# A perceiver block on one core: the first batch's set-up rearranged, value tiles issued in two steps

### What is the reference?

```python
def _L0_xattn_ref(Q, K, Wq, bq, Wk, bk, Wv, bv, Wo, bo, g0, b0, g1, b1):
    H = 16
    Qp = Q @ Wq + bq
    Kp = K @ Wk + bk
    Vp = Kp @ Wv + bv
    # split into 16 heads of width 16
    scores = jnp.einsum('bhqd,bhkd->bhqk', Qh, Kh) / math.sqrt(dh)
    attn = jax.nn.softmax(scores, axis=-1)
    Oh = Qh + jnp.einsum('bhqk,bhkd->bhqd', attn, Vh)
    O = Oh.transpose(0, 2, 1, 3).reshape(B, Sq, D)
    O = _layernorm(O, g0, b0)
    O = O + jax.nn.gelu(O @ Wo + bo, approximate=False)
    return _layernorm(O, g1, b1)
...
x = x + _L0_xattn_ref(_layernorm(x), ctx_1024, ...)
x = x + _L0_attn_ref(_layernorm(x), ...)
return x + _L0_ffn_ref(_layernorm(x), ...)
```

### What was edited?

- `x` is loaded first of all; the loads of the weights signal on semaphores of their own.
- In the first batch the query projection moves up, the four steps that split the queries stand between key units, and ScalarE instead of SyncE issues the writes and the reads of the query parts.
- The token queries come from transposing the projected queries, with one scaled add that also adds the bias row; before, they were projected a second time with four-pass f32 products.
- The set-up block goes in among the key units of the second half.
- `kst` becomes two tiles; the set-up's scratch now shares memory with the second of them instead of with the value tiles. The second half's stacked reads wait for the end of the set-up; the fills of the value tiles move to the start.
- In every batch a value tile is issued in two steps ("w", "v"), with at most one "b" unit after each; before, up to two "b" units followed a whole tile. The step "m", which transposes the row maxima, moves from after tile 10 to after tile 11.

```diff
@@ -161,9 +161,7 @@
         cxT = [ab(f"cxT_part{n}", [P, KD, SK + SK % 2], F32R) for n in range(2)]
         kp = [ab(f"kp{n}", [P, KD, SK], BF16) for n in range(3)]
         res = ab("res", [P, RR, CH * P])
-        kst = ab("kst", [KR, H, SK], BF16)
-        qst = ab("qst", [KR, H, T], BF16)
-        qb = ab("qb", [QR, H, SQ], BF16)
+        kst = [ab("kst0", [KR, HG, SK], BF16)]
 
         setup = ExitStack()
 
@@ -175,8 +173,12 @@
         wv_sb = setup_sb("wv_sb", [P, KD, D])
         wkT = setup_sb("wkT", [P, KD, D])
         qf = setup_sb("qf", [P, KD, T])
+        qr = setup_sb("qr", [P, KD, T])
         qp = [setup_sb(f"qp{n}", [P, KD, T], BF16) for n in range(3)]
         setup.close()
+        kst.append(ab("kst1", [KR, HG, SK], BF16))
+        qst = ab("qst", [KR, H, T], BF16)
+        qb = ab("qb", [QR, H, SQ], BF16)
         vaug = ab("vaug", [P, KT, H, VW])
         osb = ab("osb", [P, H // 4 * P])
         prob = ab("prob", [P, RP, CH * P])
...
@@ -933,15 +938,16 @@
 
         def value_order():
 
-            order, w = [("v", 0), ("o", 0)], 0
+            order, w = [("w", 0), ("v", 0), ("o", 0)], 0
             for t in range(1, KT):
-                order.append(("v", t))
-                while w < min(UG, (UG * t + KT - 7) // (KT - 6)):
-                    order.append(("b", w))
-                    w += 1
-                if t == KT - 4:
-                    order.append(("p", 0))
-                if t == KT - 3:
+                for step, kind in ((2 * t, "w"), (2 * t + 1, "v")):
+                    order.append((kind, t))
+                    if w < min(UG, step * 3 // 4):
+                        order.append(("b", w))
+                        w += 1
+                        if w == UG:
+                            order.append(("p", 0))
+                if t == KT - 2:
                     order.append(("m", 0))
             return order
 
@@ -982,9 +988,12 @@
             return ([] if first else between_batches()) + value_order() + score_order(0, True)
 
 
-        FIRST_ORDER = proj_order()
-        for unit_, step in ((("k", 0), "turn x"), (("k", 1), "queries"), (("k", NC - 1), "parts")):
-            FIRST_ORDER.insert(FIRST_ORDER.index(unit_) + 1, (step, 0))
+        FIRST_ORDER = ([("t", n) for n in range(2 * KD)] + [("turn x", 0), ("k", 0), ("queries", 0)]
+                       + [("t", n) for n in range(2 * KD, 3 * KD)] + [("parts", 0), ("k", 1), ("parts", 1)]
+                       + [("t", n) for n in range(3 * KD, 4 * KD)] + [("parts", 2), ("k", 2), ("parts", 3), ("k", 3)]
+                       + [("q write", 0), ("turn q", 0), ("turn w", 0), ("k", 4), ("k", 5), ("wkv", 0), ("q read", 0),
+                          ("k", 6), ("k", 7)])
+        assert NC == 4
 
         TAIL_ORDER = []
...
         @block.sync
         def _(sp):
+            sp.dma_start(x_sb[:, :, :], x.rearrange("b s d -> (b s) d").rearrange("(t p) d -> p t d", p=P)
+                         ).then_inc(l_x, 16)
             sp.dma_start(wk_sb[:, :, :], Wk.rearrange("(k p) n -> p k n", p=P)).then_inc(l_wk, 16)
             sp.dma_start(bkc[:, :], bk.rearrange("(k p) -> p k", p=P), allow_slow_non_contiguous=True).then_inc(l_wk, 16)
-            sp.dma_start(x_sb[:, :, :], x.rearrange("b s d -> (b s) d").rearrange("(t p) d -> p t d", p=P)
-                         ).then_inc(l_x, 16)
-            for dst, src in ((wq_sb, Wq), (wv_sb, Wv), (wo_sb, Wo)):
-                sp.dma_start(dst[:, :, :], src.rearrange("(k p) n -> p k n", p=P)).then_inc(l_w, 16)
-            sp.dma_start(bqc[:, :], bq.rearrange("(k p) -> p k", p=P), allow_slow_non_contiguous=True).then_inc(l_w, 16)
-
+            sp.dma_start(wq_sb[:, :, :], Wq.rearrange("(k p) n -> p k n", p=P)).then_inc(l_wq, 16)
+            sp.dma_start(bqc[:, :], bq.rearrange("(k p) -> p k", p=P), allow_slow_non_contiguous=True).then_inc(l_wq, 16)
+            sp.dma_start(wv_sb[:, :, :], Wv.rearrange("(k p) n -> p k n", p=P)).then_inc(l_wv, 16)
+
+            def key_ones(g, n):
+                sp.dma_start(kst[g][QR:KR, n:HG, :], kst[0][QR:KR, 0:1, :].broadcast_to([KR - QR, HG - n, SK])
+                             ).then_inc(l_kones[g], 16)
 
             sp.wait_ge(s_kones, 1)
-            sp.dma_start(kst[QR:KR, 1:H, :], kst[QR:KR, 0:1, :].broadcast_to([KR - QR, H - 1, SK])
-                         ).then_inc(l_kones, 16)
-            for n, vec in enumerate((bq, bv, bo, g0, b0, g1, b1)):
-                sp.dma_start(rows[:, n, :], vec.rearrange("(a n) -> a n", a=1).broadcast_to([P, D])
+            key_ones(0, 1)
+            for n, vec in enumerate((bv, bo, g0, b0, g1, b1)):
+                sp.dma_start(rows[:, n + 1, :], vec.rearrange("(a n) -> a n", a=1).broadcast_to([P, D])
                              ).then_inc(l_rows, 16)
+            sp.dma_start(wo_sb[:, :, :], Wo.rearrange("(k p) n -> p k n", p=P)).then_inc(l_wo, 16)
             sp.dma_start(wqk[:, 0, :], w_q).then_inc(l_small, 16)
             sp.dma_start(wqk[:, 1, :], w_k).then_inc(l_small, 16)
...
@@ -1046,21 +1058,19 @@
                     sp.wait_ge(s_pv, i * UB - (1 - g) * UG)
                 for a in range(2):
                     for slot, part in enumerate((0, 0, 0, 1, 1, 2)):
-                        sp.dma_start(kst[slot:QR:6, g * HG + a * 4:g * HG + a * 4 + 4, :],
+                        sp.dma_start(kst[g][slot:QR:6, a * 4:a * 4 + 4, :],
                                      k_scr[part, g * P + a * 64:g * P + a * 64 + 64, :].rearrange("(h d) n -> d h n", d=DH)
                                      ).then_inc(l_kst[2 * g + a], 16)
 
 
-            sp.wait_ge(s_qparts, 1)
-            for n in range(3):
-                sp.dma_start(q_scr[n].rearrange("(k p) t -> p k t", p=P), qp[n][:, :, :]).then_inc(l_qw, 16)
             write_keys(0, 0, True)
-            sp.wait_ge(l_qw, 48)
-            for slot, part in enumerate((0, 1, 2, 0, 1, 0)):
-                sp.dma_start(qst[slot:QR:6, :, :],
-                             q_scr[part].rearrange("(h d) t -> d h t", d=DH)).then_inc(l_qst, 16)
             stack_keys(0, 0, True)
             write_keys(0, 1, True)
+
+            sp.wait_ge(s_wk2, 1)
+            sp.wait_ge(s_qtp, 2)
+            sp.wait_ge(l_qw, 48)
+            key_ones(1, 0)
             stack_keys(0, 1, True)
             with nc.Fori(1, NB, engines=(ET.SP,)) as i:
...
@@ -1080,9 +1090,11 @@
                 pool.affine_select(out=m[:, :], in_=m[:, :], compare_op=ALU.not_equal, fill=1.0, base=0,
                                    pattern=[[-1, P]], channel_multiplier=1).then_inc(s_const, 1)
             pool.wait_ge(s_const, 4)
-            pool.memset(kst[QR:KR, 0, :], 1.0).then_inc(s_kones, 1)
+            pool.memset(kst[0][QR:KR, 0, :], 1.0).then_inc(s_kones, 1)
             pool.wait_ge(s_kones, 1)
             pool.wait_ge(s_half, 1)
+            pool.memset(vaug[:, :, :, DH:VW], 1.0).then_inc(s_ones, 1)
+            pool.memset(osb[:, :], 0.0).then_inc(s_ones, 1)
             pool_pow(pool, 1, range(NT))
 
             pool.wait_ge(s_pow, 1)
@@ -1107,9 +1119,6 @@
                     pool.wait_ge(l_qst, 96)
                     pool.wait_ge(s_k3, NKP)
                     batch_queries(0)
-                    pool.wait_ge(s_qt, 3)
-                    pool.memset(vaug[:, :, :, DH:VW], 1.0).then_inc(s_ones, 1)
-                    pool.memset(osb[:, :], 0.0).then_inc(s_ones, 1)
                     pool.wait_ge(s_ones, 2)
                 for t in range(KT):
...
@@ -1157,6 +1166,27 @@
                             act.wait_ge(s_qps, m + 1)
                             act.activation(qf[:, m, :], bk_[:, :], ACT.Identity, bias=bqs[:, m:m + 1],
                                            scale=DH ** -0.5).then_inc(s_qf, 1)
+                    elif kind == "q write":
+                        act.wait_ge(s_qparts, 1)
+                        for part in range(3):
+                            act.dma_start(q_scr[part].rearrange("(k p) t -> p k t", p=P), qp[part][:, :, :]
+                                          ).then_inc(l_qw, 16)
+                    elif kind == "q read":
+                        act.wait_ge(l_qw, 48)
+                        for slot, part in enumerate((0, 1, 2, 0, 1, 0)):
+                            act.dma_start(qst[slot:QR:6, :, :], q_scr[part].rearrange("(h d) t -> d h t", d=DH)
+                                          ).then_inc(l_qst, 16)
+                    elif kind == "turn w":
+                        for m in range(KD):
+                            act.wait_ge(s_wtr, m + 1)
+                            act.activation(wkT[:, m, :], bank[m][:, 0:D], ACT.Copy).then_inc(s_wT, 1)
+                        act.activation(wqkT[:, :, :, :].rearrange("p a k q -> p (a k q)"),
+                                       bank[1][:, D:D + 2 * KD * QD], ACT.Copy).then_inc(s_smallc, 1)
+                        act.activation(b1c[:, :], bank[1][:, D + P:D + P + E_ * FT], ACT.Copy).then_inc(s_smallc, 1)
+                    elif kind == "wkv":
```

(204 more changed lines are left out.)

### What did one profiled run look like?

The page is one execution under the profiler, slowest core; times in us unless marked ns, Lnnn a source line. Parts: engine busy times, 40 slices in busy tenths (PEclk is TensorE's granted clock), DMA queues, the critical chain, the costliest instruction groups (busy, mean ns, idle before and its releaser), DMA issues.

```text
span 660.3 us, 15335 instructions
## 1 busy us (share of the span) xinstructions
PE 581.6 (88%) x5429; PEld 402.7 (61%) x5429; DVE 339.3 (51%) x736; ACT 302.8 (46%) x578; POOL 175.9 (27%) x241
## 2 busy tenths in 40 slices
PE   3867999999999999999999999999998455499997
PEld 2654667567666766766676676667666324256665
DVE  3645663665565376556636655663661656322221
ACT  2412665555565555556555555655555121022222
POOL 2224322502332250233225023313540100400111
PEclk9966999999999999999999999999999575589999
DMA  9688637815863781586378158607820910268882
GB/s 226 137 238 220 136 109 201 216 29 191 210 145 99 199 211 37 187 213 147 99 197 220 31 183 214 149 0 198 214 52 1 267 53 0 77 226 288 293 294 80
DMA packets 67446, 103.77 MB, mean 157 GB/s; under 512 B 7616, under 2 KB 46257, under 8 KB 67424
## 3 DMA queue, kind: packets, MB, share of 16 engines
q1 hardware_dynamic: 53312, 88.79, 50.5%
q10 hardware_dynamic: 13296, 13.12, 6.7%
q0 software_dynamic: 816, 1.58, 0.7%
HBM read 77.86 MB, written 25.59 MB: 157 GB/s over the span
## 4 chain that ended last, share of the span: by engine, by line
PE 70%; DVE 10%; DMA 6%; issue 5%; ACT 3%; SPq 2%; POOL 2%; DVEq 0%; POOLq 0%; ACTq 0%
PE bank L1369 15%; PE bank L1324 9%; PE bank L1286 9%; PE bank L1353 9%; PE bank L1299 8%; PE bank L723 5%; PE bank L742 4%; PE bank L1302 3%; PE bank L1268 2%; DMA kst<-k_parts 2%; DVE cxT_part L1463 2%; DMA x_sb<-in_x 1%; DVE mx L1487 1%; POOL kp L1104 1%; DVE res L1474 1%
## 5 line engine op out<-in xcount | busy, mean ns | idle before, releaser
L1487 DVE TENSOR_REDUCE mx<-bank 128x1 f32<-128x512 f32 x192 | 126.6, 688 | 65.7 <-PE bank L1324 65.2
L1193 ACT ACTIVATE prob<-bank 128x512 f32<-128x512 f32 (+1 forms) x208 | 123.2, 594 | 61.8 <-PE bank L1353 61.1
L1369 PE MATMUL bank<-prob,vaug 128*34 128x128 f32 (+1 forms) x1664 | 123.3, 275 | 0.0
L1104 POOL TENSOR_TENSOR kp<-res,kp 128x512 bf16<-128x512 f32 x64 | 59.3, 926 | 177.1 <-DVE kp L1481 175.9
L1286 PE MATMUL bank<-cxT_part,wk_part 128*128 128x512 f32 (+1 forms) x384 | 93.9, 383 | 2.9 <-DVE res L1474 2.9
L1202 ACT ACTIVATE res<-bank 128x512 f32<-128x512 f32 (+1 forms) x104 | 61.2, 597 | 71.6 <-PE bank L1302 54.6
L1369 PEld LDWEIGHTS bank<-prob,vaug 128*34 128x34 f32 (+1 forms) x1664 | 84.8, 111 | 11.7 <-issue 0.7
L1353 PEld LDWEIGHTS bank<-qst,kst 99*128 99x128 bf16 (+1 forms) x1664 | 61.0, 100 | 47.4 <-issue 30.4
L1120 POOL TENSOR_TENSOR vaug<-res 128x256 f32<-128x256 f32 (+1 forms) x104 | 75.3, 734 | 54.2 <-ACT res L1202 54.2
L1299 PE MATMUL bank<-wkv_parts,cxT_part 128*128 128x512 f32 (+1 forms) x208 | 87.5, 445 | 2.0 <-DVE qtok L1543 2.0
L1474 DVE SCALAR_TENSOR_TENSOR res<-bank,bkc,kp 128x512 f32<-128x512 f32 x64 | 40.5, 633 | 92.1 <-ACT kp L1178 92.1
(11 more groups left out here) (183 smaller groups left out, 530.8 us busy)
## 6 DMA issues: line engine op xcount, KB each, us to landing
kst<-k_parts SPq DMA_DIRECT2D x192, 200.1 KB, 5.2
w_sb<-in_L_ffn_W SPq DMA_DIRECT2D x18, 1024.0 KB, 5.9
cx<-in_ctx ACTq DMA_DIRECT2D x24, 512.0 KB, 4.4
k_parts<-kp SPq DMA_DIRECT2D x48, 256.0 KB, 4.6
k_parts<-kp SPq DMA_DIRECT2D x48, 144.2 KB, 4.2
qst<-q_parts SPq DMA_DIRECT2D x6, 256.0 KB, 4.9
a_slots<-empty SPq DMA_DIRECT2D x1, 1419.0 KB, 12.3
x_slots<-empty SPq DMA_DIRECT2D x1, 1408.0 KB, 6.2
```

What stands on the lines that cost most here:

```text
L1104: pool.tensor_tensor(kp[2][:, g, c * CH * P:c * CH * P + w], res[:, k % RR, 0:w], kp[1][:, g, c * CH * P:c * CH * P + w], ALU.subtract).th ...
L1193: act.activation(prob[0:rows_, n % RP, :], bkS[n % 2][0:rows_, :], ACT.Exp).then_inc(s_exp, 1)
L1369: mm = pe.matmul(bkO[r:r + 2 * VW, (jj // 2) * P:(jj // 2 + 1) * P], vaug[0:keys(t), t, 2 * jj:2 * jj + 2, :].rearrange("p h v -> p (h v)" ...
L1487: dve.tensor_reduce(mx[:, g * NPJ + j, c:c + 1], bkX[n % 2][:, :], AX.X, ALU.max).then_inc(s_mx, 1)
```

### How fast was the old version?

| | before |
|---|---|
| time, median of 3 runs | 663.28 us (661.97 to 663.65) |
| profiled execution, own time | 662.42 us |
| profiled execution, span | 660.3 us |
| TensorE (PE) busy in the span | 581.6 us, 88% |
| VectorE (DVE) busy | 339.3 us, 51% |
| ScalarE (ACT) busy | 302.8 us, 46% |
| GpSimd (POOL) busy | 175.9 us, 27% |
| mean granted TensorE clock | 0.937 of full speed |
| TensorE share of the chain that ended last | 70% |

### What did the forecast say?

The first row-maximum unit, waiting for stacked keys, was taken to set the first batch's pace, with TensorE nearly full behind it. 663.3 minus 5 us, with zero for value tiles and maxima, gave 658.3 us, range 652 to 663.

### Did it help?

Run time went up by 3.4%.

The changed kernel takes 685.88 us (median of 4 runs, 684.67 to 687.83) against 663.29 us: ratio 1.0338, 95% interval 1.0308 to 1.0368. It is slower by 3.4%.

A forecast was written before the change was run, and what follows sets the result against it.

The forecast's parts named there:

- the later transposition of the maxima: Behind the first batch: moving the maxima step can cost a few tenths per batch; booked at zero.
- the two-step value tiles: Behind the first batch: can win at most about 1.6 us of row-maximum units' waits for VectorE; booked at zero.
- way to the other side: Query reads land late, maxima step exposes ScalarE's copy by 0.5 us in eight batches: about 664 us; slower given 0.12.
- The first row-maximum unit: First batch: starts at 51 us instead of 56.12, 5 us earlier, as key reads leave the queue behind query reads.
- The keys: First batch: SyncE's stacked key reads no longer stand behind 4.95 us of query-read issues, which gives part back.
- The second bound: First batch: the query copy, its reads issued by ScalarE after the set-up, may hold the first row-maximum unit at about 52 us.

### Why was the prediction wrong?

**The main cause.** The new order of the value stage makes the whole loss. The change took the kernel from 663.29 to 685.88 us. That order alone, put into the kernel before, took 685.50 us; with the old order put back into the changed kernel, it took 663.29 us. The order costs time in two places: in each of the seven later batches TensorE goes over more often between value matmuls and row-maximum matmuls (1.33 us) and waits for a copy behind the later transposition of the maxima (about 0.6 us), and in the first batch its clock stays at the lower level (some 8 us, an estimate). The forecast booked nothing for either.

- **The step that failed: the two-step value tiles, at most 1.6 us to win and zero booked.** The forecast took TensorE's recorded waits for VectorE at the row-maximum units, 1.6 us over seven batches, as the only thing that the interleaving could move. It read these waits wrongly: all seven (0.23 us each) stand among the scores and not in the value stage, and they are the same after the change. And it did not price a change-over between two kinds of matmul, which shows as busy time of the matmuls and as no wait of theirs. There were seven groups of row-maximum units per batch and there are thirteen now. From the transposition of the outputs to that of the maxima a batch takes 13.31 us with ten value tiles before and 15.34 us with eleven after; less 0.70 us for the extra tile that is 1.33 us more, or 0.22 us net for each of the six added change-overs. A tile with two units shows the price itself: 1.46 us with the pair behind the tile, 1.77 us with two single units, 0.31 us for one more change-over. Six times that, less the 0.55 us per batch that the old pairs lost, mostly waiting for VectorE ahead of their second unit, is 1.31 us. With the tiles split but the units in pairs, the tile took 1.45 us and the kernel 667.11: the number of change-overs counts, not the split.
- **The later transposition of the maxima: the sign was right, the size too small.** The forecast allowed a few tenths per batch, half a microsecond in its way to the other side, and booked zero. A batch is 1.95 us longer in all (57.91 and 59.86 us), so about 0.6 us comes behind the maxima step: the first score unit waits for ScalarE's copy of the maxima and takes 0.67 us instead of 0.34. Moving that step back did not win it: TensorE then waited 0.8 us per batch for VectorE, because the last row-maximum unit itself comes later, inside tile 9 and not behind tile 7. Seven times 1.95 us is 13.7 us; the stretch from the first to the last score unit grew by 12.8, as a wait of 0.8 us for keys in the second batch is gone.
- **Not foreseen at all: the first batch's clock.** In the first value stage the granted clock stayed at 1.2 GHz for 24 us, where it had come back after 5, and the stage took 25.9 us instead of 15.8. If a later batch's 1.95 us is taken off the 10.0, some 8 us are left for the clock, by this estimate. It follows the order of the units and not the idle time ahead of them: with single units between half tiles in the old first batch it stayed low as well, and with the old order behind a wait of 13.8 us it rose within some 7 us of the first unit. How the order keeps it low is not shown.
- **The first row-maximum unit, forecast at 51 us, 5 us earlier, started at 58.99 us.** The keys came as forecast: those that the unit needs had landed by about 50.2 us, where they had released it at 56.12 before. The second bound failed, the copy of the queries, put at 52 us: it was done at 58.9. On a queue of their own the query reads landed after a median of 9.6 us (at most 16.9) instead of 4.9. With these reads issued by SyncE ahead of the key reads the unit started at 52.5 us. So 3.7 of the 5 us came although the query reads stood in front of the key reads again; SyncE, which no longer waited for the query parts first, began the key writes at 28.65 us in that run, against 35.72 before. With the old value order as well, the kernel took 661.30 us, a ratio of 0.994 (0.992 to 0.997) to the kernel before measured with it (665.58 us). A gain of about 4 us was there, without the two steps that hid it.
- **The forecast's way to the other side** had late queries and a slower maxima step and ended at 664 us. Both happened. Together they explain under a third of the loss: 2.9 us of later start and seven times 0.6 us, of the 25.7 us by which the span grew.

What the change-over consists of is not settled. The two kinds of matmul differ in the part of the array that they use: 128 by 128 for the values, two halves of 96 by 64 side by side for the maxima. The Trainium skill's page "TensorEngine Tiling (Array Packing)", section "Key Properties", says that changing the tiling mode drains TensorE. The 0.31 us per added change-over agrees with that, but no run here kept the alternation and took the mode away. Going to another number format does not cost it by itself: bf16 score matmuls on 99 by 128 follow a value matmul after 0.12 us, like one value matmul another, where a row-maximum unit follows after 0.21. Nor does every change of the part used have the full price: a single row-maximum unit holds TensorE for 0.33 us ahead of a value matmul, but for 0.24 us ahead of the weighted sum (128 by 34).

### What carries over to other kernels?

Before interleaving two kinds of matmul more finely, price a change-over in the timeline: compare the start-to-start time of one unit alone with the step that a second unit adds to a group (here 0.33 us and 0.23 us), and add the late starts on either side. Here TensorE was 88% busy on the page before and still lost time by a finer mix. The idle time in the row of its weight loads shows such places (15.0 us before and 31.3 after in the seven later batches), while the row of its matmuls records no wait there. Before a recorded wait is booked as something to win, find out at which place of the program it stands. Where a transfer is moved off a crowded issuing queue, ask what it will share the DMA engines with: here program order on one queue had been giving the query reads precedence (landed after a median of 4.9 us, 9.6 on a queue of their own).

### What did the hardware show that was not expected?

TensorE's row can be fully busy while the clock stays at its lower level: 20.00 of 20 us busy at a granted clock of 0.50, with single row-maximum units between half value tiles. In the four kernels with single units it came back 2.5 to about 4 us after the last of them; in the four with the units in pairs it came back among them, 5 to 10 us after the first.
